# Edge-by-node one-hots of a graph layer on ScalarE, and list loads, a fill and a reduction moved at the seams

## The chip, the cores and the metric

The kernel runs on one core of a Trainium2 chip, as one launch. The metric is the device time of that launch in microseconds (us). A core has TensorE (PE in the profile), VectorE (DVE), ScalarE (ACT), GpSimd (POOL) and SyncE (SP), which run side by side and wait for each other by semaphores, and 16 DMA engines. SBUF is the memory of 128 partitions, PSUM the banks into which TensorE writes.

## What is computed

One layer on 6250 nodes of 256 features. `xn` is x normalised. Two branches are added to x: a graph attention (GNN) with 206,250 edges, and a linear attention over all nodes ("mix"). Then a mixture of four experts follows, whose gates come from a second graph attention ("FFN" graph) over 131,072 drawn edges. Cut to what matters:

```python
# GNN: edges (i, j) = (idx_i, idx_j); 4 heads of 64
Wh = (h @ W.T + b).reshape(N, HEADS, HEAD_DIM)
e = leaky_relu(alpha_src[idx_i] + alpha_dst[idx_j], 0.2)
ex = exp(e - segment_max(e, idx_i)[idx_i])
att = ex / segment_sum(ex, idx_i)[idx_i]
out = segment_sum(att[:, :, None] * Wh[idx_j], idx_i)
...
# whole layer
xn = layernorm(x)
x = x + gnn(xn, edge_index) + mix(xn)
x = x + experts(layernorm(x), gates from the second graph attention)
```

## The kernel before

There are five blocks with barriers between them: `sort_and_project`, `gnn_groups`, `combine`, `ffn_groups_and_experts` and `gate`. No scheduler orders the work. Each engine has a program written out by hand, and semaphores tie the programs together. `m.slots` and `m.weights` are two large SBUF regions that every block divides anew.

**sort_and_project** (to 900 us) builds for each graph a list of edges sorted by destination block. A block is 128 nodes, and there are 49. VectorE sorts by compare and exchange (lines 241 to 249), first along rows in *phases* 1 to 10, then across partitions, for which TensorE turns the keys and ScalarE copies them back. In the *gaps* between, other work goes. Beside the first sort go the projections of x, and beside the second the mix branch in batches of tiles: `front` (TensorE, line 978) multiplies, `mixed_rows` (VectorE, lines 812 to 819) divides, `back` (TensorE and ScalarE, lines 987 to 1000 and 596 to 600) projects and adds. Two tables say after which phase and in which gap a batch stands: `MIXED_AFTER_PHASE` and `MIXED_IN_GAP`. In the phases TensorE does `back` of all batches but the last, and it then does that one ahead of the next `front`. When the second sort is done, `list_pairs` (VectorE) has SyncE store the ranks, GpSimd gather them in pairs (line 496), and makes from them the lanes and the list `ffn_sorted` (lines 782 to 791). After that `least_v` (lines 886 and 1988 to 2026) takes minima and maxima over all nodes, with TensorE and ScalarE in between, and makes the column `v`, which ScalarE stores into the GNN's table (line 618).

**gnn_groups** (900 to 2785 us) goes through the edges in 428 groups of 4 x 128 edges, 4 groups a trip, 107 trips, each group with its own buffer `rows[u]`. SyncE loads the list first (`load`, line 1047), VectorE decodes it and clears the accumulator (`decode`, lines 1050 to 1057). Then, per group k of a trip's four u:
- GpSimd (line 1586) gathers the source rows by an indirect DMA for each 128 edges, into `rows[u]`, as soon as the sums of group k-4 are done. There are 4 gathers for u = 0, and 3 for each other u, whose first 128 rows TensorE fetches instead from a contiguous window (line 1742) and ScalarE copies into place (`move_row`, line 1638). That makes 13 gathers a trip.
- ScalarE also copies the next indices (line 1624) after it has seen the gather land.
- VectorE makes two kinds of one-hot: `one_hot` (edge by node, f32, line 1649), which is the weight side of the sums, and `one_hot_t` (node by edge, bf16, line 1654), with which TensorE spreads node terms to edges (line 1730). It then makes products (line 1672), weights and messages (lines 1678 and 1681) and adds the sums to the accumulator (line 1689).
- TensorE sums the messages by destination (line 1748): `sums(k - 2)` stands behind `terms(k)`, and `terms(k)` waits for the messages of k-2.

**combine** makes the new x, its normalisation and the second table. **ffn_groups_and_experts** does the same as the GNN's loop for the second graph, in 212 groups of 4 gathers (line 1372), with the experts' matrix products (`make`, line 1141, and `contract`, line 1161) and gelus (line 1151) woven in on TensorE and ScalarE. **gate** mixes the experts' rows.

The lines that matter most in the GNN's loop:

```python
eng.tensor_tensor(one_hot[u], lanes_of_block.unsqueeze(1).broadcast_to([P, TG, P]), lanes,
                  ALU.is_equal).then_inc(one_hot_ready, 1)          # 1649, VectorE
...
eng.wait_ge(summed, (i - 1) * U + u + 1)                            # GpSimd, ahead of gathers
```

## Time and profile before

| | us |
|---|---|
| median of 3 runs | 4090.28 |
| these runs | 4085.13 to 4094.89 |
| profiled execution, its own time | 4092.29 |
| its span | 4090.5 |
| busy: TensorE / VectorE / ScalarE / GpSimd | 3381.7 / 2947.0 / 751.7 / 2146.0 |
| GNN's gathers, first to last | 903.9 to 2760.8 |
| second graph's gathers, first to last | 2917.3 to 3984.6 |

The profile is one execution. Its page sums over stages with different limits, so it is read stage by stage below: the windows view for the busy time of each engine, the waits view for who waits for whom, the timeline for what stands next to what. "issue" as a releaser is time in which an engine waited for nothing that the profile shows. Indirect DMAs on GpSimd are recorded while their descriptors are made; the data land later.

### The profile page before, as it was taken

Reading aid. Unit: us, or ns where it says so; the run is one execution under the profiler, and the core shown is the slowest. Engines: PE = TensorE matmul, PEld = TensorE weight load, DVE = VectorE, ACT = ScalarE, POOL = GpSimd, SP = SyncE. Lnnn points to the kernel's source line nnn. Section 1 sums busy time; section 2 is a strip of 40 time slices with the busy share of each in tenths; the row PEclk is TensorE's granted clock in tenths of the full one; section 3 lists DMA queues with packets and bytes.
Section 4 is the critical chain, followed back from the end, with each engine's and each line's share of the span. In section 5 each row is a group of like instructions: output and inputs, shape, how many; then the busy total and the mean of one; then the engine's idle time right before and its main releaser. Section 6 shows DMA issues by size and latency. Waiting matters only on the chain. (4 is left out here: it accounts for less than half of the span.)

```text
span 4090.5 us, 82686 instructions
## 1 busy us (share of the span) xinstructions
PE 3381.7 (83%) x20840; PEld 2605.0 (64%) x20841; DVE 2947.0 (72%) x6957; ACT 751.7 (18%) x2250; POOL 2146.0 (52%) x2264
## 2 busy tenths in 40 slices
PE   2988766728888888888888888885699999999985
PEld 2766555616666666666666666664467677777773
DVE  8988887967878888887888888866445455555547
ACT  5433311201111111111111111105111111111103
POOL 0000000026777777777777777760377777777770
PEclk7988878869999999999999999995699999999967
DMA  3111121136777777777777777782143343333328
GB/s 119 59 35 36 35 68 53 42 65 198 215 208 217 216 214 217 215 218 208 216 217 216 217 216 216 216 178 56 37 66 71 59 71 65 65 66 65 64 50 315
DMA packets 344117, 550.18 MB, mean 135 GB/s; under 512 B 73305, under 2 KB 243248, under 8 KB 343841
## 3 DMA queue, kind: packets, MB, share of 16 engines
q1 hardware_dynamic: 220994, 310.36, 25.4%
q0 software_dynamic: 94192, 208.34, 21.6%
q10 hardware_dynamic: 28782, 29.85, 2.6%
q8 instruction: 50, 0.82, 0.1%
q14 instruction: 99, 0.80, 0.1%
HBM read 492.68 MB, written 55.65 MB: 134 GB/s over the span
## 5 line engine op out<-in xcount | busy, mean ns | idle before, releaser
L1586 POOL DMA_INDIRECT slots<-gnn_table,slots x1391 | 1331.9, 958 | 561.6 <-issue 383.3
L1372 POOL DMA_INDIRECT slots<-ffn_table,slots x848 | 801.1, 945 | 422.7 <-issue 240.5
L1748 PE MATMUL bank<-slots 128*128 128x260 f32 x3424 | 902.8, 409 | 0.3 <-DVE slots L1681 0.3
L1748 PEld LDWEIGHTS bank<-slots 128*128 128x128 f32 x3424 | 647.5, 199 | 88.3 <-DVE slots L1681 0.7
L1730 PE MATMUL four_banks<-terms,slots 128*128 x5136 | 345.0, 170 | 283.4 <-DVE slots L1681 234.3
L1730 PEld LDWEIGHTS four_banks<-terms,slots 128*128 128x128 bf16 x5136 | 271.0, 97 | 476.6 <-issue 404.8
L1681 DVE TENSOR_TENSOR slots<-slots,four_banks 128x1040 f32<-128x1040 f32 x428 | 529.3, 1237 | 14.6
L1742 PE MATMUL four_banks<-weights 128*128 128x272 f32 x1926 | 501.8, 397 | 3.5 <-ACT slots L1638 2.7
L1689 DVE TENSOR_TENSOR acc<-acc,bank 128x260 f32 x856 | 361.8, 423 | 139.1 <-DVE acc L1689 100.5
L1649 DVE TENSOR_TENSOR slots<-four_banks,weights 128x512 f32<-128x512 f32 x428 | 294.4, 688 | 177.8 <-issue 177.8
L1742 PEld LDWEIGHTS four_banks<-weights 128*128 128x128 f32 x1926 | 371.6, 193 | 76.7 <-ACT slots L1638 3.2
L496 POOL DMA_INDIRECT acc<-ffn_ranked,slots x9 | 8.7, 967 | 781.4 <-DMA ffn_ranked<-acc 779.0
L1161 PEld LDWEIGHTS bank<-weights,slots 128*128 128x128 f32 x1568 | 307.1, 196 | 134.9 <-issue 96.0
L1161 PE MATMUL bank<-weights,slots 128*128 128x256 f32 x1568 | 383.8, 389 | 5.0 <-DVE slots L1172 3.8
L1429 DVE TENSOR_TENSOR acc_f<-acc_f,bank 128x20 f32 x848 | 148.9, 176 | 303.4 <-DVE acc_f L1429 160.1
L241 DVE TENSOR_TENSOR acc<-acc 128x512 f32<-128x512 f32 (+2 forms) x352 | 314.0, 892 | 30.6 <-ACT acc L321 19.2
L242 DVE TENSOR_TENSOR acc<-acc 128x512 f32<-128x512 f32 (+2 forms) x352 | 311.7, 886 | 0.0
L1624 ACT COPY slots<-weights 128x4 int32 (+1 forms) x428 | 83.4, 196 | 1014.4 <-DMA slots<-gnn_table,slots 984.2
L1638 ACT COPY slots<-four_banks 128x272 f32<-128x272 f32 x321 | 123.7, 385 | 665.9 <-PE four_banks L1742 665.8
L1491 PE MATMUL bank<-slots 128*128 128x20 f32 x1696 | 236.9, 276 | 7.5 <-DVE acc_f L1429 7.5
L1491 PEld LDWEIGHTS bank<-slots 128*128 128x128 f32 x1696 | 220.1, 203 | 8.1 <-issue 7.7
L1141 PE MATMUL bank<-wide,weights 128*128 (+2 forms) x416 | 209.6, 630 | 0.0
(358 smaller groups left out, 3907.7 us busy)
## 6 DMA issues: line engine op xcount, KB each, us to landing
weights<-gnn_table SPq DMA_DIRECT2D x321, 408.0 KB
slots<-gnn_lanes SPq DMA_DIRECT2D x428, 128.0 KB
slots<-ffn_lanes SPq DMA_DIRECT2D x212, 128.0 KB
expert_rows<-slots SPq DMA_DIRECT2D x48, 512.0 KB
slots<-gnn_table,slots POOLq DMA_INDIRECT x1391
wide<-expert_rows SPq DMA_DIRECT2D x8, 2048.0 KB, 14.4
slots<-ffn_table,slots POOLq DMA_INDIRECT x848
weights<-gnn_offsets SPq DMA_DIRECT2D x107, 96.0 KB
```

The source lines that it names most:

```text
L241: dve.tensor_tensor(to_lo, lo, hi, ALU.min).then_inc(t.step, 1)
L242: dve.tensor_tensor(to_hi, lo, hi, ALU.max).then_inc(t.step, 1)
L1161: last = nc.tensor.matmul(self.ps_y[bank], self.hidden[o][:, c, t * P:(t + 1) * P], self.w2[:, e, c, :], start=c == 0, stop=c == self.FC - 1)
L1372: eng.indirect_dma_start(out=rows[u][:, t, :], out_offset=None, in_=m.table[g], in_offset=bass.IndirectOffsetOnAxis(ap=slot_index[u][:, t: ...
L1491: ins = nc.tensor.matmul(ps_sum[:, t, :], one_hot[u % 2][:, t, :], rows[u][:, t, 0:g.acc], start=True, stop=True)
L1586: eng.indirect_dma_start(out=rows[u][:, t, :], out_offset=None, in_=m.table[g], in_offset=bass.IndirectOffsetOnAxis(ap=slot_index[u][:, t: ...
L1649: eng.tensor_tensor(one_hot[u], lanes_of_block.unsqueeze(1).broadcast_to([P, TG, P]), lanes, ALU.is_equal).then_inc(one_hot_ready, 1)
L1681: eng.tensor_tensor(msg, msg, weight[o].unsqueeze(3).broadcast_to([P, TG, H, W]), ALU.mult).then_inc(messages_ready, 1)
L1689: eng.tensor_tensor(at, at, ps_sum[u % 2][j], ALU.add).then_inc(added, 1)
L1730: last = nc.tensor.matmul(ps_e[o][:, t, :], one_hot_t[o][:, t, :], m.terms[:, bass.ds(b, 1), c, :].rearrange("p o w -> p (o w)"), start=c ...
L1742: last = nc.tensor.matmul(ps_row, source_one_hot[r][:, t, :], windows[t][:, r, :], start=r == 0, stop=r == SPAN - 1)
L1748: last = nc.tensor.matmul(ps_sum[u % 2][t // g.tp], one_hot[u][:, t, :], rows[u][:, t, 0:g.acc], start=t % g.tp == 0, stop=t % g.tp == g.t ...
```

## The change

Six edits:

1. In the GNN's loop ScalarE makes `one_hot`. For each 128 edges it takes Square of (lane of the edge - node number) on 128x128, with the lane as a per-partition bias, then for the group Relu of (1 - square) on 128x512, after a wait on itself. It does so for group k+2 between the move of the fetched row and the wait for the gather of group k. VectorE keeps `one_hot_t` only, and TensorE waits for `one_hot` by a semaphore of its own.
2. The list of the GNN is read back into SBUF by SyncE during the second sort; `gnn_groups` loads none, and VectorE decodes at once.
3. The accumulator (128x13000) is cleared by ScalarE, with Copy of ones and a scale of 0, after its first index copies and ahead of its first one-hots.
4. `least_v` and its inputs stand in `list_pairs` ahead of the wait for the gathered pairs, on TensorE ahead of the turning of the pairs.
5. The mix batches after phases 5 to 9 stand after phases 6 to 10, with 3, 3, 4, 4 and 3 tiles in place of 3, 3, 3, 4 and 4.
6. The second graph's list is loaded in `combine`, into room of its own; the first expert unit's four `make` and gelu steps stand ahead of the loop.

```diff
-MIXED_AFTER_PHASE = {5: 3, 6: 3, 7: 3, 8: 4, 9: 4}
+MIXED_AFTER_PHASE = {6: 3, 7: 3, 8: 4, 9: 4, 10: 3}
...
+            sp.wait_ge(key_values_ready, 4)
+            sp.wait_ge(list_saved, 16)
+            sp.dma_start(m.weights[:, 0:GNN.s * GNN.tp].bitcast(I32), m.sorted[GNN][:, 0:GNN.s * GNN.tp]).then_inc(list_back, 16)
             sp.wait_ge(ranked, 1)
...
+                least_values()
                 dve.wait_ge(pairs_in, 16 * TURNS)
...
+            least_v_products(nc, pe, m, ps_s, least)
             pe.wait_ge(expanded, 1)
...
             last.then_inc(expanded_turned, 1)
-            least_v_products(nc, pe, m, ps_s, least)
...
         for i, (a, b) in enumerate(parts):
-            dve.wait_ge(list_in[i], 16)
+            if g is FFN:
+                dve.wait_ge(list_in[i], 16)
...
-            if i == 0 and g is GNN:
-                step(dve.memset(m.acc[:, :], 0.0))
+            dve.sem_inc(own("lanes_decoded"), 1)
...
         def group(i, u, more):
             if u >= U - BY_PE:
                 move_row(i, u)
+            if more(2):
+                one_hots(i * U + u + 2, (u + 2) % U)
             if more(U):
                 eng.wait_ge(gathered[u], (i + 1) * (16 * len(by_pool(u))))
                 alone(eng)
                 indices(i + 1, u)
+
+        def one_hots(k, u):
+
+            if not isinstance(k, int) or k >= U:
+                eng.wait_ge(summed, k - U + 1)
+            for t in range(TG):
+                ins = eng.activation(one_hot[u][:, t, :], m.iota_n[:, :], ACT.Square, scale=-1.0, bias=lane[:, bass.ds(k * TG + t, 1)])
+            ins.then_inc(apart_ready, 1)
+            eng.wait_ge(apart_ready, k + 1)
+            eng.activation(one_hot[u], one_hot[u], ACT.Relu, scale=-1.0, bias=m.ones[:, 0:1]).then_inc(one_hot_ready, 1)
...
+        eng.activation(m.acc[:, :], m.ones[:, 0:1].broadcast_to([P, (NB + 1) * g.acc]), ACT.Copy, scale=0.0).then_inc(n("acc_zeroed"), 1)
         eng.wait_ge(n("decoded"), 2)
+        eng.wait_ge(n("lanes_decoded"), 2)
+        one_hots(0, 0)
+        one_hots(1, 1)
         loop(eng, group, peel_first=True)
...
-            eng.tensor_tensor(one_hot[u], lanes_of_block.unsqueeze(1).broadcast_to([P, TG, P]), lanes,
-                              ALU.is_equal).then_inc(one_hot_ready, 1)
...
         def sums(k, u):
+            eng.wait_ge(one_hot_ready, k + 1)
             eng.wait_ge(messages_ready, k + 1)
...
+        for u in range(U):
+            x.make(eng, nc, 0, 0, 0, u)
         loop(eng, group)
...
+            sp.dma_start(ffn_list, m.sorted[FFN][:, 0:FFN.fits]).then_inc(ffn_list_in, 16)
             sp.wait_ge(table_ready, 1)
```

ScalarE at the start of the GNN's block. L1624 (L1644 in the changed kernel) copies indices, L1638 (L1670) moves a fetched row. Before:

```order
L1624 COPY slots<-weights 128x4 x5
L1638 COPY slots<-four_banks 128x272
L1624 COPY slots<-weights 128x4
L1638 COPY slots<-four_banks 128x272
L1624 COPY slots<-weights 128x4
```

And changed:

```order
L1644 COPY slots<-weights 128x4 x4
L1674 ACTIVATE acc<-ones 128x13000
L1661 ACTIVATE slots<-iota_n,weights 128x128 x4
L1664 ACTIVATE slots<-slots,ones 128x512
L1661 ACTIVATE slots<-iota_n,weights 128x128 x4
L1664 ACTIVATE slots<-slots,ones 128x512
L1661 ACTIVATE slots<-iota_n,weights 128x128 x4
L1664 ACTIVATE slots<-slots,ones 128x512
L1644 COPY slots<-weights 128x4
L1670 COPY slots<-four_banks 128x272
```

The clearing and the one-hots of three groups now stand ahead of the first move of a fetched row, and one group's one-hots ahead of each later one.

VectorE after the second sort, where L782 to L791 make lanes and list from the gathered pairs, and L1993 on is `least_v`. Before:

```order
L778 CAST ffn_blocks_of<-acc 1x288
L782 TENSOR_SCALAR acc<-acc 128x1152
L783 TENSOR_TENSOR acc<-acc,slots 128x1152
...
L791 TENSOR_SCALAR acc<-four_banks 128x1152
L886 TENSOR_REDUCE narrow<-h2 1x1
L887 TENSOR_SCALAR narrow<-narrow 1x1
L1993 TENSOR_REDUCE small<-att 128x4
```

And changed, where L795 is the former L782:

```order
L790 CAST ffn_blocks_of<-acc 1x288
L777 TENSOR_REDUCE narrow<-h2 1x1
L778 TENSOR_SCALAR narrow<-narrow 1x1
L2027 TENSOR_REDUCE small<-att 128x4
...
L795 TENSOR_SCALAR acc<-acc 128x1152
L796 TENSOR_TENSOR acc<-acc,slots 128x1152
```

The whole of `least_v` stands ahead of the first instruction that needs the pairs.

## Rows read from the trace of the kernel before

**Rows 1.** Windows view, one stretch: busy PE, PEld, DVE, ACT, POOL; clock; DMA share; GB/s.
```profile
...
1000.00:1500.00 500.00, 437.18 (x2862) 341.76 (x2860) 403.07 (x902) 56.07 (x204) 362.01 (x379) 0.97 0.74 215
...
```

**Rows 2.** Waits view, 1000 to 2700 us: who waited for what, us, times, longest.
```profile
...
POOL slots L1586 <- issue: 357.1, 1164, 1.3
...
PE four_banks L1730 <- DVE slots L1681: 208.1, 179, 2.0
...
POOL slots L1586 <- PE bank L1748: 103.0, 106, 2.1
...
DVE acc L1689 <- PE bank L1748: 22.1, 29, 1.3
...
```

**Rows 3.** Groups by line and shape: count, busy us, mean ns, idle before.
```profile
...
L1586 POOL DMA_INDIRECT slots<-gnn_table,slots x1391 | 1331.9, 958 | 561.6 <-issue 383.3 <-PE bank L1748 135.9 <-ACT slots L1624 42.3
...
L1649 DVE TENSOR_TENSOR slots<-four_banks,weights 128x512 f32<-128x512 f32 x428 | 294.4, 688 | 177.8 <-issue 177.8
...
L1638 ACT COPY slots<-four_banks 128x272 f32<-128x272 f32 x321 | 123.7, 385 | 665.9 <-PE four_banks L1742 665.8
...
L553 ACT ACTIVATE slots<-slots 128x512 f32<-128x512 f32 x49 | 31.0, 632 | 0.0
...
L2290 ACT ACTIVATE slots<-ident,gates 128x128 f32<-128x128 f32 x72 | 22.9, 390 | 21.7 <-issue 10.8 <-PE bank L2326 4.6 <-ACT acc L2295 2.3
...
```

**Rows 4.** Timeline of the gather loop: start, length, engine, line, idle before.
```profile
...
1512.12 2.00 PE L1748 MATMUL bank<-slots 128*128 128x260 f32 x8
...
1513.95 1.54 PE L1742 MATMUL four_banks<-weights 128*128 128x272 f32 x6
...
1514.89 0.94 POOL L1586 DMA_INDIRECT slots<-gnn_table,slots  x1 [0.75 <-PE bank L1748]
...
1517.47 1.54 PE L1742 MATMUL four_banks<-weights 128*128 128x272 f32 x6
...
```

**Rows 5.** Timeline after the sort; last line: the DMA view (KB, us to landing).
```profile
...
870.38 0.76 DVE L782 TENSOR_SCALAR acc<-acc 128x1152 int32<-128x1152 int32 x1 [13.21 <-DMA acc<-ffn_ranked,slots]
...
878.27 0.26 DVE L886 TENSOR_REDUCE narrow<-h 1x1 f32<-1x128 f32 x1
...
886.10 0.38 ACTq L618 DMA_DIRECT2D gnn_table<-v  x1
...
889.20 0.57 DVE L2025 TENSOR_TENSOR terms<-att,terms 128x392 bf16<-128x392 f32 x1
...
ffn_sorted<-acc SPq DMA_DIRECT2D x1, 576.0 KB, 2.8
```

**Rows 6.** Timeline at the start of the gather block.
```profile
...
900.19 0.80 SPq L1047 DMA_DIRECT2D weights<-gnn_sorted  x2
...
905.04 10.89 DVE L1057 MEMSET acc<- 128x13000 f32 x1 [2.77 <-issue]
...
928.60 1.24 DVE L1681 TENSOR_TENSOR slots<-slots,four_banks 128x1040 f32<-128x1040 f32 x1
...
933.84 0.94 POOL L1586 DMA_INDIRECT slots<-gnn_table,slots  x1 [12.74 <-PE bank L1748]
```

**Rows 7.** Windows view of one microsecond after the sort.
```profile
...
895.00:896.00 1.00, 0.00 (x0) 0.00 (x0) 0.00 (x0) 0.00 (x0) 0.00 (x0) 0.50 0.35 4
...
```

**Rows 8.** Timeline of VectorE in the second sort.
```profile
...
607.83 0.17 DVE L812 TENSOR_SCALAR slots<-four_banks 128x8 f32<-128x8 f32 x1 [1.04 <-PE four_banks L978]
...
670.88 0.40 DVE L248 SCALAR_TENSOR_TENSOR acc<-acc 128x128 f32<-128x128 f32 x1 [1.90 <-ACT acc L321]
...
684.20 0.17 DVE L812 TENSOR_SCALAR slots<-four_banks 128x8 f32<-128x8 f32 x1 [10.73 <-PE four_banks L978]
...
```

**Rows 9.** Second graph: waits view, 2930 to 3980 us, then timeline of its start.
```profile
POOL slots L1372 <- issue: 236.5, 766, 2.0
...
2915.86 0.18 DVE L1449 TENSOR_SCALAR slots<-weights 128x16 int32<-128x16 int32 x1 [9.75 <-DMA weights<-ffn_sorted]
...
2917.25 0.94 POOL L1372 DMA_INDIRECT slots<-ffn_table,slots  x1 [155.51 <-ACT slots L1379]
...
```

More of the change, by code:

```diff
@@ L1067, in gnn_groups, with far_dve @@
     near, far = groups_near(nc, m, GNN, own, index, lane), groups_far(nc, m, GNN, own, index, lane)
+    def far_dve(dve):
+        dve.memset(m.acc[:, :], 0.0).then_inc(own("acc_zeroed"), 1)
+        dve.wait_ge(own("acc_zeroed"), 1)
+        far["dve"](dve)
     with nc.Block() as block:
@@ L1071, in _ @@
         def _(sp):
-            load(sp)
             either(m, sp, near["sp"], far["sp"])
@@ L1086, in _ @@
             decode(dve)
-            either(m, dve, near["dve"], far["dve"])
+            either(m, dve, near["dve"], far_dve)
         @block.tensor
@@ L1293, in ffn_near @@
     index, lane = lists["index"].bitcast(I32), lists["lane"].bitcast(BF16)
-    lane_room = x.scratch.bitcast(I32)[:, 0:g.fits]
+    lane_room = x.lane_room.bitcast(I32)
     parts = [(0, U * TG), (U * TG, g.fits)]
@@ L1309, in ffn_near @@
     ps_sum = m.ps[0][:, 0:TG * g.acc].rearrange("p (t w) -> p t w", t=TG)
-    list_in, decoded, list_step = [n(f"list_in{i}") for i in range(2)], n("decoded"), n("list_step")
+    decoded = n("decoded")
     indexed, gathered = n("indexed"), [n(f"gathered{u}") for u in range(U)]
@@ L1354, in group @@
                           ).then_inc(lanes_in[u], 16)
-        for i, (a, b) in enumerate(parts):
-            eng.dma_start(index[:, a:b], m.sorted[g][:, a:b]).then_inc(list_in[i], 16)
         loop(eng, group)
@@ L1386, in group @@
                 indices(i + 1, u)
-            if is_unit(i):
+            if is_unit(i) and (not isinstance(i, int) or i):
                 x.gelu(eng, i, q, q % 2, u)
@@ L1499, in group @@
                 sums(k - 2, (u - 2) % U)
-            if is_unit(i):
+            if is_unit(i) and (not isinstance(i, int) or i):
                 x.make(eng, nc, i, j, q, u)
@@ L1503, in group @@
                 x.contract(eng, nc, i - 1, (q + 3) % NE, (q + 1) % 2, u)
+        for u in range(U):
+            x.make(eng, nc, 0, 0, 0, u)
         loop(eng, group)
@@ L2056, in combine @@
                + [("halves", NB * 6), ("den", NB * H), ("mean", NB), ("var", NB), ("room", NB), ("w_gat", 2 * K), ("att", 2 * K)])
+    ffn_list, _ = Experts.list_room(m)
+    assert sum(v.shape[1] for v in s.values()) <= NE * FC + NE * D + 2 * FC * Experts.ST * P
     w_gat, halves = s["w_gat"].rearrange("p (k n) -> p k n", k=2), s["halves"].rearrange("p (b n) -> p b n", b=NB)
```

48 lines of the change are left out of this document (28 added, 20 removed).

## The prediction

> **What bounds the kernel now.** I read the windows view first, to see which engine is full in which stage, then the waits view of the longest stage, then the timeline of one trip and of the seams. The longest stage is the GNN's loop of gathers, 904 to 2785 us. In 500 us of it VectorE is busy for 403, TensorE for 437 and GpSimd for 362, which looks as if GpSimd had room [rows 1]. It has little. Its 379 gathers are 29.15 trips of 13, so a trip of four groups takes 17.15 us. A gather is recorded at 0.958 us [rows 3], and about 0.30 more passes before the next even when nothing is waited for: 357.1 us in 1164 cases between 1000 and 2700 us [rows 2]. GpSimd then waits 106 times, 103.0 us in all, for TensorE's sums [rows 2], which free the buffer that a gather fills. The usual 0.30 is inside each of these, so the real waiting is 103.0 - 106 x 0.30 = 71 us of 1700, or 0.72 us a trip. **GpSimd alone would need 16.4 us a trip.**
>
> TensorE waits 208.1 us in that stretch, 2.1 a trip, for VectorE's messages [rows 2]: alone it needs 17.15 - 2.1 = 15.05. VectorE waits only 22.1 us for sums [rows 2], 0.2 a trip; the rest of its idle time is its own (loads of block numbers, its own semaphores), so it needs 16.9 alone. So VectorE leads, GpSimd is 3% behind it and TensorE 11%. That order is the base of the forecast.
>
> **The loop of gathers.** The change takes L1649, the edge-by-node one-hots, from VectorE: 0.688 us a group [rows 3], 2.75 a trip. VectorE's need falls from 16.9 to 14.2. The next bound is not TensorE's 15.05 but GpSimd's 16.4, which the change doesn't touch. Of a possible 2.75 us a trip, 0.72 arrives. Over 1000 to 2700 us that is 71 us. Before 1000 us a few such waits more are worth 3. From 2700 us on I count nothing, since there the transfers are late by themselves. I leave 5 us for waits that stay, because gathers land unevenly. **Minus 69 us**; bounds 55 (a quarter of the waits stay) and 94 (all go, and each gather also falls from its mean of 0.958 to the 0.94 of [rows 4]: 13 x 0.018 x 99 = 23 more).
>
> For this the buffer's own cycle must fit into 16.4 us: sums, wait, three gathers of 1.25, 2 to 3.4 us of landing, products, messages, terms and sums. From the sums at 1512.12 to the gather at 1514.89 [rows 4] it is 2.8 with the sums in it; with 3.5 of gathers, 2.8 of landing, 2 of VectorE and 1 of terms about 13. That leaves 3 us.
>
> **ScalarE's new work.** No row has Square with a pointer as bias on 128x128. The nearest is L2290 with a pointer as scale, 0.390 us; four in a row start about 0.30 apart, 1.3 us together. Relu on 128x512 is nearest to L553's Exp, 0.632 [rows 3]. With a wait on itself of 0.1 to 0.26 the one-hots of a group cost 2.1 us; if every Square took its full 0.39 and a register step beside it 0.2, 3.2. To this come the index copy (0.2) and in three of four groups the move of L1638, 0.385 [rows 3]. A trip is 4 x 2.1 + 0.8 + 1.2 = 10.4 us, at worst 14.8, under 16.4. Queued behind the one-hots on ScalarE is the move of the fetched row, for which TensorE's next fetch waits. The one-hots begin when sums end, about where a fetch starts, and fetches start 3.5 apart (1513.95 and 1517.47 [rows 4]) or more. ScalarE then needs 2.1 + 0.2 + 0.4 + 0.3 of latencies = 3.0: it fits, with half a microsecond over. At the upper end it is 4.1, which delays two fetches a trip by 0.6; TensorE's 15.05 would become 16.3, still not the bound. I take 2.1 and zero cost.
>
> A rule speaks against this edit. The Trainium skill ("ScalarE: Activation LUTs", Rules for kernel authors) wants relu and other simple arithmetic on VectorE, not on ScalarE. By that page's cost of an ACTIVATE (280 ns + 0.833 ns per element, 93 ns of overlap) the five would be an estimated 1.9 to 2.0 us, about three times what VectorE takes; the rule holds for the instruction, and the sum would be the same, as ScalarE waits for most of a trip.
>
> **The sort of the second graph.** A batch of three tiles moves from after phase 5 to after phase 10. There VectorE waits 1.90 us for keys to come back [rows 8], and the batch's 1.7 hide in it. Phase 6 no longer finds its batch late: 1.04 us and two shorter ones of 0.7 [rows 8]. In the first gap VectorE waits 10.73 us for TensorE, which first does the four tiles left from phase 9 [rows 8]; three remain, so a quarter of it goes. 1.7 + 2.2 + 2.5 = **minus 6.4** (3 to 9).
>
> **The seam before the gathers.** Now, after the sort, VectorE idles 13.21 us for the pairs and resumes at 870.38; its list ends at 878.27; then comes the chain of least values, 7.8 us until the column v is stored at 886.10 [rows 5]. That store has 48-byte pieces, and its queues are still busy at 895 to 896 us [rows 7]. The next block starts at 900.19 [rows 6], 4.3 later. In the changed kernel the chain of 11.5 us (to its last cast) runs in the 13.21 of idleness; its store goes out near 865 and lands by 875. The last thing is then the store of the second list, issued at 878.4 and 2.8 in landing [rows 5]: 881.2 + 4.3 = 885.5 instead of 900.2. If v's small packets hold up the pairs by 1 us, 13.5 are left: **minus 13.5** (9 to 15). The list read back on SyncE stands behind a wait for the key values and ahead of the store of the ranks; both come early in the second sort, long before its ranks, so the wait costs nothing.
>
> **The start of the gathers.** The list is in SBUF already and VectorE no longer clears 10.89 us of accumulator [rows 6]. But the clearing goes to ScalarE, ahead of its first one-hots. For 13000 columns no ACT row exists: the rise from L1638 (272 columns) to L553 (512) gives 1.03 ns a column, that from L2290 (128) 0.63, so 8 to 13.5 us; I take the middle, 11. Counted on the clock of before: index copies to 902, clearing to 913, one-hots of three groups to 919.5, then the move of the first fetched row at 920.3. For it VectorE's products of group 1 wait, and its messages of group 0 stand behind those: 920.8 instead of 928.60; so the first gather that waits for sums comes at 926.0 instead of 933.84 [rows 6]. Half of what VectorE gains is given back on ScalarE: **minus 8** (5 to 11).
>
> **The second graph.** There GpSimd is full already: 236.5 us between gathers in 766 cases [rows 9] is 0.309 each, and 848 x (0.945 + 0.309) = 1063 of the 1068 us that they take. The four matrix products and gelus done before the loop take 8 us from TensorE, which is not the bound. What counts is that VectorE need not wait for the list at 2915.86, so gathers start 1.7 before 2917.25 [rows 9], and a few waits. **Minus 4** (1 to 9).
>
> **The sum.** 69 + 6.4 + 13.5 + 8 + 4 = 101 us off the profiled execution's own 4092.3 (span 4090.5, 1.8 around it) is 3991; that execution lies 2 us over the median of 4090.3, so I say **3989 us**.
>
> **Rivals.**
> - *ScalarE's order.* The move of the fetched row comes late behind the one-hots, and TensorE waits for it instead of for messages. For it speaks how little is over (0.5 us), against it that even the upper price doesn't reach 16.4. The loop then gains 0 to 40: 4018 to 4058. Chance 0.12.
> - *VectorE alone was the limit.* By the busy shares [rows 1] GpSimd has 28% free; if gathers could close up, TensorE's 15.05 would bind: 2.1 x 104 = 218 us in the loop, 3840. Against it stand the 0.30 us in 1164 unwaited cases [rows 2]. Chance 0.03. The Trainium skill ("Perfetto Trace Analysis", Identifying the Most-Contended Engine) takes occupancy as the measure for GpSimd too, which would point this way.
> - *Slower.* ScalarE becomes the bound in the loop, if each Square with its register step costs far more than L2290. ScalarE fills a trip of 17.15 when the one-hots of a group cost 3.8; with 32 us won elsewhere the whole is slower from 3.9 on, 0.78 a Square. At 4.2 a trip is 18.8: 1.65 x 104 - 32 = +140, 4230. Chance 0.04.
> - *Nothing to measure:* ScalarE between the two, and the seams' gain eaten up. Chance 0.01.
>
> **How the numbers follow.** The forecast has 0.80, with its own range of 3955 to 4020. The range that should hold 8 times in 10 also takes in the better half of the first rival: 3950 to 4030. About 0.2%, 8 us, is what a measurement of this kernel can tell from no change. Faster 0.95, same 0.01, slower 0.04.
>
> **What would show it.** In the changed profile gathers should follow each other every 1.25 us, with under 15 us of excess waits for sums between 1000 and 2700; a trip 16.4 to 16.5; VectorE should wait for gathered rows or sums, ScalarE be busy 10 to 11 us a trip. The next block after the sort should start some 20 us earlier, and VectorE's first messages come 20 after its first decode. I am wrong if ScalarE's move ends TensorE's waits, if the gap between gathers isn't 0.30, or if gathers themselves grow longer.

## The result, and the profile after

The changed kernel takes 4043.04 us (median of 4 runs, 4031.02 to 4047.22). The kernel before, run beside it, takes 4088.76 us (4085.13 to 4094.89). The ratio is 0.9884, with a 95% interval of 0.9865 to 0.9903. It is faster, by 1.2%, but less than half of the 101 us forecast arrived (46 us), and the time lies above the upper end of the range, 4030 us. The profiled execution took 4042.61 us (span 4040.8).

Where the rest stayed away is seen by cutting both profiled spans at the same events. These are the timeline's rows for GpSimd, first of the kernel before, then of the changed kernel (the first gather of pairs after the sort; the first gather of the loop; the first that waits for sums; the last of the loop; the first of the second graph). Of before, rows 6 already hold 933.84 and rows 9 hold 2917.25.

```profile
857.12 1.16 POOL L496 DMA_INDIRECT acc<-ffn_ranked,slots  x1 [778.99 <-DMA ffn_ranked<-acc]
...
903.90 0.94 POOL L1586 DMA_INDIRECT slots<-gnn_table,slots  x1 [35.64 <-ACT slots L1624]
...
2760.80 0.95 POOL L1586 DMA_INDIRECT slots<-gnn_table,slots  x1 [0.30 <-issue]
```

```profile
846.01 1.16 POOL L500 DMA_INDIRECT acc<-ffn_ranked,slots  x1 [768.52 <-DMA ffn_ranked<-acc]
...
880.82 1.71 POOL L1606 DMA_INDIRECT slots<-gnn_table,slots  x1 [23.54 <-ACT slots L1644]
...
904.10 0.94 POOL L1606 DMA_INDIRECT slots<-gnn_table,slots  x1 [6.41 <-PE bank L1782]
...
2716.77 0.95 POOL L1606 DMA_INDIRECT slots<-gnn_table,slots  x1 [0.30 <-issue]
...
2869.18 1.22 POOL L1389 DMA_INDIRECT slots<-ffn_table,slots  x1 [151.47 <-ACT slots L1396]
```

| stretch | before | after | won | forecast |
|---|---|---|---|---|
| start to the first gather of pairs (sort) | 857.1 | 846.0 | 11.1 | 6.4 |
| to the first gather of the loop (seam) | 46.8 | 34.8 | 12.0 | 13.5 |
| to the first gather that waits for sums (start) | 29.9 | 23.3 | 6.7 | 8 |
| to the last gather of the loop | 1827.0 | 1812.7 | 14.3 | 69 |
| to the first gather of the second graph | 156.5 | 152.4 | 4.0 | in the 4 |
| the rest | 1173.3 | 1171.6 | 1.6 | in the 4 |

The stretches add up to the 49.7 us by which the spans differ. Everything outside the loop came to 35.4 us where 31.9 had been forecast. The loop alone gave 14 in place of 69.

Next the windows view of the loop in the changed kernel. The columns are those of rows 1.

```profile
1000.00:1500.00 500.00, 449.72 (x2917) 356.30 (x2917) 341.73 (x805) 277.98 (x806) 368.36 (x387) 0.93 0.75 220
1500.00:2000.00 500.00, 452.29 (x2873) 360.36 (x2873) 335.08 (x790) 268.94 (x790) 362.51 (x381) 0.91 0.73 215
2000.00:2500.00 500.00, 452.01 (x2871) 359.92 (x2870) 333.29 (x790) 268.97 (x790) 363.32 (x382) 0.90 0.74 216
```

VectorE is relieved as planned: 335 us of 500 where it had 403 [rows 1]. ScalarE has 269. Yet GpSimd starts 381 gathers where it had started 379, so a trip takes 17.06 us and not 16.4. What moved the other way is the third column from the end: the granted clock is 0.90 to 0.93 where it was 0.97 [rows 1], and TensorE is busy 452 us where it was 437, with the same matrix products. The groups view of the whole span says on which (the first line is of the kernel before, the others of the changed kernel):

```profile
L1748 PE MATMUL bank<-slots 128*128 128x260 f32 x3424 | 902.8, 409 | 0.3 <-DVE slots L1681 0.3
...
L1606 POOL DMA_INDIRECT slots<-gnn_table,slots x1391 | 1326.5, 954 | 533.9 <-issue 340.5 <-PE bank L1782 124.8 <-ACT slots L1644 68.6
L1782 PE MATMUL bank<-slots 128*128 128x260 f32 x3424 | 985.2, 438 | 1.5 <-DVE slots L1714 1.5
L1661 ACT ACTIVATE slots<-iota_n,weights 128x128 f32<-128x128 f32 x1712 | 546.8, 390 | 786.1 <-PE bank L1782 785.8 <-issue 0.3
...
L1664 ACT ACTIVATE slots<-slots,ones 128x512 f32<-128x512 f32 x428 | 309.0, 722 | 14.2
```

A product of the sums (L1782, L1748 before) takes 438 ns; before it was 409. A gather is 954 ns [958 in rows 3]. The waits view, 1000 to 2700 us, answers rows 2 (the first line is once more of the kernel before):

```profile
DVE weights L1662 <- PE four_banks L1742: 18.3, 91, 0.2
...
ACT slots L1661 <- PE bank L1782: 735.5, 393, 4.1
POOL slots L1606 <- issue: 316.2, 1037, 0.4
...
DVE acc L1722 <- PE bank L1782: 196.3, 181, 1.8
PE four_banks L1763 <- DVE slots L1714: 168.0, 112, 2.6
...
POOL slots L1606 <- PE bank L1782: 106.7, 119, 4.2
...
DVE weights L1695 <- PE four_banks L1775: 55.6, 87, 0.7
...
PE four_banks L1775 <- ACT slots L1670: 2.7, 2, 2.3
```

GpSimd still waits 106.7 us for sums (103.0 before); less the usual 0.30 in each of the 119 that is 71 us, as much as before. VectorE's wait for TensorE's fetch, ahead of its source one-hots, grew from 0.2 to 0.65 us a trip. VectorE waits 196.3 us for sums where it waited 22.1. TensorE still waits for messages, 168.0 us (208.1 before). ScalarE is held up by TensorE and holds up nobody: TensorE waited for its move of the fetched row twice, 2.7 us in all.

One trip shows how these hang together. Timeline of TensorE in the changed kernel, then of VectorE, then of GpSimd:

```profile
1509.37 1.54 PE L1775 MATMUL four_banks<-weights 128*128 128x272 f32 x6
...
1511.58 1.99 PE L1782 MATMUL bank<-slots 128*128 128x260 f32 x8
1515.15 1.04 PE L1763 MATMUL four_banks<-terms,slots 128*128 x12 [1.58 <-DVE slots L1714]
1516.07 3.52 PE L1782 MATMUL bank<-slots 128*128 128x260 f32 x8
```

```profile
1511.04 1.14 DVE L1695 TENSOR_SCALAR weights<-weights 128x384 f32<-128x384 bf16 x3 [0.65 <-PE four_banks L1775]
...
1513.12 0.18 DVE L1705 TENSOR_TENSOR slots<-slots,four_banks 128x32 f32<-128x32 f32 x1
...
1513.71 1.24 DVE L1714 TENSOR_TENSOR slots<-slots,four_banks 128x1040 f32<-128x1040 f32 x1
```

```profile
1520.37 0.95 POOL L1606 DMA_INDIRECT slots<-gnn_table,slots  x1 [0.89 <-PE bank L1782]
```

The windows view of one microsecond inside the slow sums (the clock is the third column from the end):

```profile
1517.00:1518.00 1.00, 1.00 (x3) 0.79 (x3) 0.97 (x3) 0.00 (x0) 0.71 (x1) 0.50 0.73 208
```

Once a trip VectorE waits 0.65 us for TensorE's last fetch (ends at 1510.9), since the source one-hots of the next trip (L1695) stand in its list there; then come the adding, the products and at last the messages (L1714). For these TensorE waits 1.58 us. It had worked for 16 us without a break. Its next sums take 3.52 us and not 2.00: the granted clock between 1517 and 1519 is 0.50, the lower of the two levels (1.2 GHz and not 2.4). GpSimd, whose buffer these sums free, waits 0.89 (0.30 of it the usual gap). I took all such groups of sums off the timeline between 1000 and 2700 us. In the changed kernel 85 of 398 took more than 2.4 us, 81 of them next after a wait of more than 1.4 us, of which there were 89. The kernel before had such a wait too, once in each of 99 trips (1.86 us in most), but only 25 of its 397 groups were slow, all of them next after it. Two of its trips, 17 us apart, one without slow sums and one with:

```profile
1507.05 0.99 PE L1730 MATMUL four_banks<-terms,slots 128*128 x12 [1.86 <-DVE slots L1681]
1507.90 2.00 PE L1748 MATMUL bank<-slots 128*128 128x260 f32 x8
...
1519.29 0.94 PE L1730 MATMUL four_banks<-terms,slots 128*128 x12 [0.28 <-DVE slots L1681]
...
1523.96 1.00 PE L1730 MATMUL four_banks<-terms,slots 128*128 x12 [1.86 <-DVE slots L1681]
1524.82 3.38 PE L1748 MATMUL bank<-slots 128*128 128x260 f32 x8
```

Between about 1320 and 1490 us the changed kernel has no wait over 1.3 us and one slow group of sums (at 1396), at a mean clock of 0.99. TensorE's timeline there:

```profile
1460.84 0.94 PE L1763 MATMUL four_banks<-terms,slots 128*128 x12 [0.92 <-DVE slots L1714]
1461.68 1.99 PE L1782 MATMUL bank<-slots 128*128 128x260 f32 x8
1464.56 1.03 PE L1763 MATMUL four_banks<-terms,slots 128*128 x12 [0.89 <-DVE slots L1714]
```

Its waits are split in two of 0.9, and a trip takes 16.4 us on the mean of the stretch. So the loop can run as forecast, and mostly doesn't.

### The profile page after: what moved, and what is told of

Same layout as the page of the kernel before. It is cut to its first block and busy times, and to the rows that moved or that the text cites. A ratio compares the mean times of both kernels' runs of the same rounds, so it can differ in the third digit from the quotient of the medians.

```text
span 4040.8 us, 87134 instructions
## 1 busy us (share of the span) xinstructions
PE 3407.9 (84%) x20840; PEld 2650.4 (66%) x20841; DVE 2675.9 (66%) x6527; ACT 1545.5 (38%) x4391; POOL 2141.8 (53%) x2264
## 3 DMA queue, kind: packets, MB, share of 16 engines
q1 hardware_dynamic: 220706, 310.36, 25.6%
## 5 line engine op out<-in xcount | busy, mean ns | idle before, releaser
L1782 PE MATMUL bank<-slots 128*128 128x260 f32 x3424 | 985.2, 438 | 1.5 <-DVE slots L1714 1.5
L1661 ACT ACTIVATE slots<-iota_n,weights 128x128 f32<-128x128 f32 x1712 | 546.8, 390 | 786.1 <-PE bank L1782 785.8
L1782 PEld LDWEIGHTS bank<-slots 128*128 128x128 f32 x3424 | 702.9, 216 | 111.0 <-issue 1.9
L1714 DVE TENSOR_TENSOR slots<-slots,four_banks 128x1040 f32<-128x1040 f32 x428 | 529.3, 1237 | 14.7
L1763 PEld LDWEIGHTS four_banks<-terms,slots 128*128 128x128 bf16 x5136 | 252.5, 97 | 358.7 <-issue 283.7
L1763 PE MATMUL four_banks<-terms,slots 128*128 x5136 | 309.3, 170 | 206.7 <-DVE slots L1714 189.8
L1664 ACT ACTIVATE slots<-slots,ones 128x512 f32<-128x512 f32 x428 | 309.0, 722 | 14.2
L1396 ACT COPY slots<-weights 128x4 int32 (+1 forms) x212 | 41.1, 195 | 673.1 <-DMA slots<-ffn_table,slots 657.6
L1687 DVE TENSOR_SCALAR slots<-slots 128x512 bf16<-128x512 bf16 x428 | 159.1, 372 | 197.1 <-PE four_banks L1763 148.6
L1509 PEld LDWEIGHTS bank<-slots 128*128 128x128 f32 x1696 | 221.2, 204 | 8.3 <-issue 7.9
## 6 DMA issues: line engine op xcount, KB each, us to landing
wide<-expert_rows SPq DMA_DIRECT2D x8, 2048.0 KB, 14.3
```

Source lines behind the costliest of these rows:

```text
L1509: ins = nc.tensor.matmul(ps_sum[:, t, :], one_hot[u % 2][:, t, :], rows[u][:, t, 0:g.acc], start=True, stop=True)
L1661: ins = eng.activation(one_hot[u][:, t, :], m.iota_n[:, :], ACT.Square, scale=-1.0, bias=lane[:, bass.ds(k * TG + t, 1)])
L1714: eng.tensor_tensor(msg, msg, weight[o].unsqueeze(3).broadcast_to([P, TG, H, W]), ALU.mult).then_inc(messages_ready, 1)
L1763: last = nc.tensor.matmul(ps_e[o][:, t, :], one_hot_t[o][:, t, :], m.terms[:, bass.ds(b, 1), c, :].rearrange("p o w -> p (o w)"), start=c ...
L1782: last = nc.tensor.matmul(ps_sum[u % 2][t // g.tp], one_hot[u][:, t, :], rows[u][:, t, 0:g.acc], start=t % g.tp == 0, stop=t % g.tp == g.t ...
```

## The experiments

My theory (A in the expectations): the low clock behind the long wait holds the loop, as each slow group of sums makes GpSimd late, and the lateness keeps the long wait in place. Rivals: B, ScalarE's work or its order holds it; C, the cycle of buffers and landings holds it, and the clock is only seen. Unless a diff says otherwise, it is against the changed kernel.

**e1, e2, e4, e5: where the loop's gain went.** e1 makes the edge-by-node one-hots on VectorE again:

```diff
-            if more(2):
-                one_hots(i * U + u + 2, (u + 2) % U)
...
         def node_one_hots(k, u, arrivals):
+            eng.tensor_tensor(one_hot[u], lanes_of_block.unsqueeze(1).broadcast_to([P, TG, P]), lanes,
+                              ALU.is_equal).then_inc(one_hot_ready, 1)
```

> The changed kernel with the edge-by-node one-hots of the gather loop made by VectorE again, as before; all edits at the seams, the sort and the second graph stay. What the ScalarE edit is worth by itself is the difference to 4043. Theory A (the seams gave what was forecast, and the loop gave only what the traces show, about 14 us up to its last gather): 4057, range 4050 to 4062; the granted clock in the loop back at 0.97. The forecast's own division (loop 69, the rest 32) would be 4058 as well if the rest held, so this run mostly tests the size of the rest. If instead the ScalarE work costs time in the loop and seams won more than 32: below 4043.

Measured 4079.55 us (4062.61 to 4086.6, 10 runs), ratio 0.9962 (0.9945 to 0.998). This is above the range: all other edits together give 0.4%, some 16 us, not 32. Its profile shows where. The first gather that waits comes 25.7 us earlier than before (908.1), but a trip takes 17.25 us where it took 17.13, with 29 slow groups of sums in 394. From that gather to the loop's last it is 1843 us where it was 1827, so the loop ate a good part of what the seams gave; why its trips are longer than before is open. Set against e1, the ScalarE edit was worth some 32 us in the changed kernel (0.9962 against 0.9884), more than the 14 us of the table.

e2 fills TensorE's long wait with spare products:

```diff
             word = next_word(eng, i, u, word)
+            if u == 0 and (not isinstance(k, int) or k):
+                for _ in range(8):
+                    nc.tensor.matmul(spare, m.iota_n[:, :], m.iota_n[:, :], start=True, stop=True)
             terms(k, u, word)
```

> The changed kernel, in which TensorE does 8 spare matmuls of 128x128 (into an unused bank) once a trip, just before the terms of the trip's first group, where it otherwise waits 1.6 us for messages. Theory A (the low granted clock that follows that wait makes the next sums take 3.4 us instead of 2.0, GpSimd waits for them, and the pattern repeats; without it a trip takes 16.5 as between 1400 and 1490 us): sums at 2.0 in nearly all cases, clock in the loop above 0.97, trip 16.5, 4043 - 0.55 x 104 = 3986 (3975 to 4000), although TensorE does more. Theory B (ScalarE's work or its place in the order holds the loop, or its writes slow the other engines): unchanged or slower, 4040 to 4060. Theory C (the cycle of buffers and landing times holds it at 17.05, and the clock only shows in TensorE's busy time): 4043.

e4 moves the source one-hots on VectorE:

```diff
-            if u == 0 and more(U):
-                source_one_hots(i + 1)
             add(k, u, word)
             if more(2):
                 products(k + 2, (u + 2) % U, i + 1 + (u + 2) // U)
+            if u == 1 and more(U):
+                source_one_hots(i + 1)
```

> The changed kernel, in which VectorE makes the next trip's three source one-hots (1.14 us, with 0.5 to 0.65 us of waiting for TensorE's fetch ahead of them) after the products of the trip's second group instead of ahead of the adding of the first. By the trace they stand in the chain of VectorE before the messages for which TensorE waits 1.6 us. Theory A (clock after the long wait): the wait shrinks below 1.0, sums stay at 2.0, trip 16.5, 3986 (3975 to 4005). Theory B (ScalarE): 4040 to 4045. Theory C (buffers and landing): some gain by the shorter chain but not to 16.5: 4020 to 4043.

e5 makes the one-hots of the first four groups alone. All later sums use these again, and don't wait for new ones, so the kernel leaves out that part of the computation:

```diff
-            if more(2):
-                one_hots(i * U + u + 2, (u + 2) % U)
+            if isinstance(i, int) and i == 0 and u < 2:
+                one_hots(u + 2, u + 2)
...
         def sums(k, u):
-            eng.wait_ge(one_hot_ready, k + 1)
+            if isinstance(k, int) and k < U:
+                eng.wait_ge(one_hot_ready, k + 1)
             eng.wait_ge(messages_ready, k + 1)
```

> The changed kernel, in which ScalarE makes edge-by-node one-hots for the first four groups alone, and the sums of all later groups use those again (that part of the computation is left out, so the sums go to wrong nodes within a block). ScalarE's work in the loop falls from about 9.5 us a trip to 2. Theory A (clock): nothing changes for TensorE, VectorE and GpSimd, so 4043 (4030 to 4048) and the clock at 0.91. Theory B (ScalarE's order or its writes hold the loop): 3980 to 4000 with a clock that recovers because waits for ScalarE vanish. Theory C (buffers): 4043.

e2 took 3988.12 us (3981.34 to 3990.76), e4 3983.33 (3979.03 to 3986.2), e5 4058.28 (4055.23 to 4060.93). The windows view from 1500 to 2000 us, of e2, of e4 and of e5:

```profile
1500.00:2000.00 500.00, 475.79 (x3494) 398.52 (x3493) 351.20 (x826) 290.54 (x826) 379.06 (x398) 0.99 0.77 225
```

```profile
1500.00:2000.00 500.00, 458.37 (x2994) 349.04 (x2993) 350.94 (x827) 296.41 (x823) 379.07 (x398) 1.00 0.77 225
```

```profile
1500.00:2000.00 500.00, 450.69 (x2887) 359.82 (x2883) 334.38 (x792) 55.41 (x206) 361.87 (x381) 0.90 0.73 216
```

e2 is the plainest of them. TensorE does more (the 8 spare products took 1.95 us a trip, twice what I had reckoned, and cover the long wait: between 1000 and 2500 us TensorE waits 70 us for messages where it waited 145, and never more than 1.2), nothing else is changed, and the loop runs with 398 gathers in 500 us, 16.33 us a trip; up to 2600 us no gap between gathers exceeds 0.4 us. Slow groups of sums fall to 7 of 404, and 55 us are gone. As TensorE was given more work and nobody less, that shows the low clock as the cause in the changed kernel, against C. That the lateness in turn keeps the long wait in place is argued and not shown. e4 comes to the same without spare work: its clock is 1.00 in this stretch, with 8 slow groups of 405 between 1000 and 2700. e5 takes away nearly all that ScalarE had been given: 55 us of work for 269, and the trips stay at 17.08, with 99 slow groups in 397. That ends B. Why e5 is 15 us slower than the changed kernel isn't settled; some 5 us lie ahead of the loop, and it has no quick stretch like the one up to 1490.

The Trainium skill ("TensorE: Matmul & The Clock Gate", A second HAM failure mode: psum-queue depth-cycling) tells of a kernel in which TensorE, cycling through its PSUM queue, idles briefly and often between groups of matmuls, and its clock goes to and fro between half and full. The clock here does the like, 0.50 and 1.00 by turns, but the idleness is another: one wait of 1.6 us for VectorE in a trip of 17.

**e6 to e9: the other terms, and the kernel before.** e6, e7 and e8 are against e4. e6 stores v later, e7 undoes the step at the seam, e8 the table.

```diff
             act.wait_ge(least[4], 1)
+            act.wait_ge(pairs_in, 16 * TURNS)
             act.dma_start(m.table[GNN].rearrange("(b p) w -> p b w", p=P)[:, :, GNN.acc:], m.v[:, :, :]).then_inc(v_saved, 16)
```

> The kernel e4 (changed kernel, source one-hots late; 3983 us), in which the store of the column v waits until the pairs have landed. In the changed kernel the pairs are issued by 857.3 and used at 866.4, 9.1 us later, with v's small packets in the same queues; before it was 870.4 after 868.3, 2.1 later. Theory: v's packets hold up the pairs by 7 us; with the wait the pairs come 6 to 7 us earlier and v still lands (12 us) before the second list: 3976.5 (3974 to 3979). Rival: the pairs are late for another reason (their reads meet the store of keys): 3983. Rival: v now lands last and the block starts no earlier: 3981 to 3985.

```diff
-                least_values()
                 dve.wait_ge(pairs_in, 16 * TURNS)
...
                     list_pairs()
+                    least_values()
...
-            least_v_products(nc, pe, m, ps_s, least)
             pe.wait_ge(expanded, 1)
...
             last.then_inc(expanded_turned, 1)
+            least_v_products(nc, pe, m, ps_s, least)
```

> The kernel e4 with the least values computed and the column v stored last after the sort, as before the change. By the forecast this step is worth 13.5 us: 3997. By the traces the stretch from VectorE's resumption after the pairs to the first gather shrank from 33.5 to 14.4 us, while the pairs came 6.7 us later by v's packets: worth 12.4, 3996 (3992 to 3999).

```diff
-MIXED_AFTER_PHASE = {6: 3, 7: 3, 8: 4, 9: 4, 10: 3}
+MIXED_AFTER_PHASE = {5: 3, 6: 3, 7: 3, 8: 4, 9: 4}
```

> The kernel e4 with the mix batches after sort phases 5 to 9 as before the change, not 6 to 10. The forecast priced this step at 6.4 us (3 to 9): 3990. In the profiled run the first gather of pairs came 11.1 us earlier than before (846.0 against 857.1), but first gathers of other runs with the new table came 5 to 6 us later than there, which leaves 5 to 6: 3988 to 3989. Rival: the order of the batches makes no difference and the scatter between executions is all: 3983.

e9 is the kernel before with e4's one edit (its diff is e4's).

> The kernel before the change, with one edit: VectorE's three source one-hots stand after the products of the trip's second group (the edit of e4). Tells whether e4's 60 us come from the shorter chain alone. Theory A (the gain of e4 is the kept clock together with VectorE's freed time): here VectorE stays the bound with 16.9 us a trip, so at most 0.25 x 104 = 26 us can be had, from the quarter of trips whose sums ran slow: 4075 (4062 to 4090), clock above 0.98. Theory C (the chain alone was the limit): 50 to 60 us also here, 4030 to 4040.

e7 took 3994.57 us (3988.52 to 3998.16) and e8 3992.75 (3988.78 to 3996.85). Against e4's 3983.33 and, measured again, 3985.18 that is about 10 and 8 us. Both sizes are rough: e4 was not timed beside them, and one and the same kernel (e12 and e15 below) came out 10 us apart in two sets. The traces agree with both. From the first gather of pairs to the first of the loop e7 needs 46.5 us and e4 36.2. The first gather of pairs comes at 854 on the mean of the four profiles with the old table (850.5 to 857.1) and at 848.3 in the thirteen with the new one (844.4 to 852.5).

e6 took 3981.87 us (3980.02 to 3985.56), no difference that could be told. The traces show what it traded. VectorE's first step on the pairs in the changed kernel, with the DMA view's line for the store of the second list (KB, us to landing), and then the same in e6, with its first step of the next block:

```profile
866.41 0.76 DVE L795 TENSOR_SCALAR acc<-acc 128x1152 int32<-128x1152 int32 x1 [8.82 <-DMA acc<-ffn_ranked,slots]
...
ffn_sorted<-acc SPq DMA_DIRECT2D x1, 576.0 KB, 2.8
```

```profile
858.36 0.76 DVE L796 TENSOR_SCALAR acc<-acc 128x1152 int32<-128x1152 int32 x1 [1.90 <-DMA acc<-ffn_ranked,slots]
...
875.90 0.17 DVE L1062 TENSOR_SCALAR weights<-weights 128x16 int32<-128x16 int32 x1 [9.57 <-PEq L191]
...
ffn_sorted<-acc SPq DMA_DIRECT2D x1, 576.0 KB, 8.0
```

v's small packets do hold up the pairs, by 7 us: from the last gather of pairs to that step it is 10.1 us, and 3.1 in e6. Freed of them the pairs are early, but now v's packets meet the store of the second list. It takes 8.0 us to land and not 2.8, and lands last: by the DMA view v's queue moves its last packets before 870 us, the list's queue is busy until about 874, and the next block starts at 875.90. From the first gather of pairs to there it is 31.0 us in e6 and 34.1 in e4, so of the 7 us about 3 are left.

e9 was the surprise: 4009.39 us (3996.59 to 4011.04), ratio 0.9805 (0.9785 to 0.9825), 79 us below before, where I had allowed 4062 at best. The windows view of e9, and VectorE's one-hots at the same place of two trips in the kernel before and in e9:

```profile
1500.00:2000.00 500.00, 452.20 (x2996) 350.96 (x2994) 420.00 (x951) 58.38 (x214) 377.80 (x399) 1.00 0.77 226
```

```profile
1499.71 0.69 DVE L1649 TENSOR_TENSOR slots<-four_banks,weights 128x512 f32<-128x512 f32 x1 [1.01 <-issue]
...
1508.59 0.69 DVE L1649 TENSOR_TENSOR slots<-four_banks,weights 128x512 f32<-128x512 f32 x1 [0.67 <-issue]
...
1516.63 0.69 DVE L1649 TENSOR_TENSOR slots<-four_banks,weights 128x512 f32<-128x512 f32 x1 [1.02 <-issue]
```

```profile
1505.72 1.26 DVE L1662 TENSOR_SCALAR weights<-weights 128x384 f32<-128x384 bf16 x3
1506.90 0.68 DVE L1649 TENSOR_TENSOR slots<-four_banks,weights 128x512 f32<-128x512 f32 x1
...
1515.01 0.69 DVE L1649 TENSOR_TENSOR slots<-four_banks,weights 128x512 f32<-128x512 f32 x1 [1.06 <-issue]
...
1530.93 0.69 DVE L1649 TENSOR_TENSOR slots<-four_banks,weights 128x512 f32<-128x512 f32 x1 [1.00 <-issue]
```

Before, 16.92 us lie between the same points of two trips, with two stops of "issue" at the places where VectorE's list loads a word of block numbers. In e9 the source one-hots stand ahead of the second load and run while it is made; that stop of 0.67 us is gone, and so is the wait of 0.2 us for the fetch. Now 15.92 us lie between. VectorE, still making every one-hot itself, is then quicker than GpSimd, and the trip is GpSimd's: 399 gathers, 16.3 us. TensorE's waits are short too (4 slow groups of sums in 409), so e9 has both gains in one, and doesn't tell how much each gave. e11 below holds the clock alone.

**e10 to e13: how much filling, and which part of e4.** e10 is against e2:

```diff
-                for _ in range(8):
+                for _ in range(2):
```

> As e2, with 2 spare matmuls a trip instead of 8 (about 0.25 us instead of 1). The wait of 1.65 us would shrink to about 1.4. In the changed kernel the few waits between 1.2 and 1.5 were followed by slow sums in 1 of 2 cases and waits below 1.2 in 2 of 9. If the low clock depends on the length of the wait: slow sums in about half of the trips, a trip near 16.7, 4010 to 4030. If any spare matmul in the wait is enough: 3988. If the amount of TensorE's work only matters: no better than 4043.

e11 is against the kernel before:

```diff
+            if u == 0 and (not isinstance(k, int) or k):
+                eng.wait_ge(moved, i * BY_PE)
+                for _ in range(8):
+                    nc.tensor.matmul(spare, m.iota_n[:, :], m.iota_n[:, :], start=True, stop=True)
             terms(k, u, word)
```

> The kernel before the change with the 8 spare matmuls of e2 at the same place (in the unused end of the fetch's bank, after a wait for the last move of a fetched row that is long done). Theory A': before the change the trip is held by VectorE's own chain at 16.9, and the clock adds a quarter of a trip's 1.5 us now and then (17.13 on the mean): 17.13 falls to 16.92, 4090 - 22 = 4068 (4060 to 4078), no slow sums. If the low clock held the loop before as it does after: 4010. If the clock had no part: 4089.

e12 is e1 with e4's edit, and e13 is against e4:

```diff
-            if u == 1 and more(U):
+            if u == 0 and more(U):
                 source_one_hots(i + 1)
```

> e1 (one-hots on VectorE, all other edits) with the source one-hots late. Tells what the ScalarE one-hots are worth once VectorE's order is mended: e9 has trips of 16.32 us with the one-hots on VectorE, e4 16.35 with them on ScalarE, both with GpSimd never waiting. Theory: the ScalarE edit is then worth nothing, this kernel equals e4: 3983 (3975 to 3990). Rival: VectorE is nearly full in e9 (84%), so ScalarE's help still shows: 3995 to 4005.

> e4 with the source one-hots one step earlier: after the products of the trip's first group, not of the second, so again ahead of the messages for which TensorE waits (their 1.14 us are still in that chain, but the adding and products stand ahead of them, and the wait for TensorE's fetch is gone). If it is the chain before the messages that makes TensorE's long wait: 1.1 us of it remain, waits of about 1.2 to 1.6 and slow sums return in many trips: 4000 to 4040. If only the wait for the fetch ahead of them mattered: 3983.

e10 took 3994.18 us (3989.25 to 4009.63), below its range. The profiled execution is the slowest of them, with 45 slow groups of 403 and trips of 16.65 us. Its waits come down to 1.1 and 1.2 us in most trips. Of 67 waits between 1.05 and 1.4 us 40 were followed by slow sums, of 22 between 0.9 and 1.05 one:

```profile
1503.69 0.61 PE L1793 MATMUL four_banks<-iota_n 128*128 128x128 f32 x4
1505.42 1.02 PE L1764 MATMUL four_banks<-terms,slots 128*128 x12 [1.12 <-DVE slots L1715]
1506.32 2.90 PE L1783 MATMUL bank<-slots 128*128 128x260 f32 x8
```

So the filling works by degrees. e11 took 4066.14 us (4061.19 to 4070.64) where 4068 was expected: one slow group of sums in 402, and trips of 16.90. Before the change VectorE's 16.9 did hold the loop, and the clock cost some 24 us on top (16 to 33 by the interval of the ratio). e13 took 3981.46 us (3973.51 to 3984.36), like e4. Its one-hots are again ahead of the messages, only the wait for the fetch is gone, and the trip is 16.36. So the 1.1 us of work in the chain did no harm where VectorE doesn't stand still for the fetch. TensorE waits for messages no less in all than in the changed kernel (184 us between 1000 and 2700, 168 there), but in 184 waits and not in 112, mostly of 0.8 to 1.1 us: the wait is split, as in the quick stretch up to 1490. 19 groups of sums in 404 are slow, and up to 2600 us GpSimd waits once, by 0.5 us.

e12 took 3974.04 us (3968.88 to 3977.91), just under its range and 9 less than e4 with the ScalarE edit left out. As the two were not timed side by side I ran them again together, as e14 (e4) and e15 (e12), with e16 (e15 and e6's wait).

> e4 once more (ScalarE one-hots, all edits, source one-hots late), beside e15 on the same chip. By e4's profile GpSimd's first gather that waits for sums waits 7.17 us at the start of the loop, since TensorE's first sums and VectorE's first products stand behind ScalarE's clearing of the accumulator and one-hots; in e12 it waits 1.16. If that is the whole difference, e14 is 6 to 9 us above e15: 3983 against 3975. Rival: the ScalarE edit is worth nothing in either direction: within 3 us of e15.

> e12 once more (one-hots on VectorE, all other edits, source one-hots late), beside e14: 3975 (3970 to 3980), 6 to 9 us below e14 if ScalarE's work costs at the loop's start alone and gives nothing in the loop, where GpSimd's gathers are back to back in both.

> e15 with the store of the column v after the pairs have landed (the edit of e6). In e6 the pairs were used at 1.90 us after VectorE was ready instead of 10.15, but v then landed last, and from the first gather of pairs to the decoding of the list it took 31.0 us against 34.1 in e4 and 32.7 in the changed kernel. So 2 to 3 us: 3972 to 3973. Rival: no difference, 3975.

e14 took 3985.18 us (3983.21 to 3990.44), e15 3983.86 (3971.99 to 3985.97), e16 3980.33 (3975.95 to 3982.74). The ratios are 0.9748, 0.9734 and 0.9733, each within 0.0013. The three can't be told apart. I had expected e15 at 3975, 6 to 9 us below e14; that didn't come. With VectorE's order mended the ScalarE edit is worth nothing that could be told. The start of the loop is a little slower with it (23.3 us from the first gather to the first that waits, 18.5 in e15), but in these two profiles e15 loses 7.5 us before the second graph (157.7 against 150.2 us from the last gather of the first to the first of the second), a stretch that scatters from 149 to 158 us over all profiles. That the edit is worth nothing agrees with the rule of the Trainium skill that the prediction weighed ("ScalarE: Activation LUTs", Rules for kernel authors), to leave such arithmetic on VectorE: with VectorE's order mended, breaking the rule brings nothing, and costs nothing either. In the changed kernel, where VectorE's order was as before, the same edit brought some 32 us.

e15 and e16 beat both kernels: by 2.7% the one before, and by some 1.5% the changed kernel, beside which they were not timed.

## Why the prediction was wrong

- **What bounds the kernel: right in its numbers.** VectorE 16.9 us a trip (e11: 16.90). GpSimd alone 16.4 (e2, e4, e9, e12: 16.32 to 16.37 between 1000 and 2600 us). But 16.9 was no need of VectorE's work: about 1 us of it came from where its source one-hots stood (e9: 15.92).
- **The loop of gathers, minus 69: the step that failed.** It went from "VectorE's need falls" straight to "the next bound is GpSimd's 16.4", by adding up what each engine needs alone. Two things were not in that sum. TensorE and VectorE wait for each other once a trip (the fetch for the source one-hots, the messages for the terms); relieving VectorE left TensorE's wait at 1.6 us, from 1.86, and let VectorE wait 0.65 us for the fetch, from 0.2. And TensorE's pace was taken as given: I called 15.05 its need, and a clock of 0.97 was in the row I quoted. In the changed kernel 85 of 398 groups of sums ran slow in place of 25 of 397, at a granted clock of 0.50 in the trip looked at, and 14.3 us arrived. With the clock held (e2) the loop gives what was forecast: 77.5 us from the first gather that waits to the last. That the whole then takes 3988 where 3989 was said is in part luck, as the loop gave 8 more than its term and the rest 5 less. (The upper bound adds up to 97 with its 3 us from before 1000, not to 94.)
- **The buffer's own cycle.** I gave it about 13 us and 3 us of room; the terms as written add up to 12.1 and leave 4.3. In the trip shown the sums took 1.5 us longer and the gather waited 0.6 beyond its usual gap, so with TensorE's wait of 1.58 us in it less than 1 us was over. TensorE's standing still for messages was not in the cycle.
- **ScalarE's new work: right.** Four Squares and the Relu were put at 2.1 us and took 2.0 (1.28 and 0.72); TensorE waited for the moved row twice between 1000 and 2700 us. The rival of ScalarE's order gave a range, 4018 to 4058, that holds the measured time, but its mechanism is not what happened, and e5 rules it out.
- **The sort, minus 6.4:** about 8 by e8, 6 by the profiles. (From its rows the terms are 1.7, 2.4 and 2.7, which makes 6.8.)
- **The seam, minus 13.5:** about 10 by e7, 12.0 by the profile. v's packets hold up the pairs by 7 us and not by 1; but from VectorE's resuming with the pairs to the first gather it is now 14.4 us (866.41 to 880.82) where it was 33.5 (870.38 to 903.90), 19 less and not 14.7, which makes up for most of it.
- **The start, minus 8:** 6.7. **The second graph, minus 4:** 4.0 ahead of its first gather, none in its 848 gathers, as they were full already, and 1.6 after them. As the stretch ahead of that gather takes from 149 to 158 us in other profiles, the 4.0 isn't shown to be the edit's.
- **The signs I named** were that ScalarE's move ends TensorE's waits, that the gap between gathers isn't 0.30, or that gathers grow longer. None of the three came. What I said the loop would look like failed: 71 us of excess waits for sums in place of under 15, and trips of 17.06 in place of 16.4 to 16.5. The sign that came, the granted clock, was not on the list.
- **The other rivals.** VectorE alone as the limit (3840) is out: in e2 and e4 GpSimd waits for nobody up to 2600 us and still needs 16.35, at 76% busy. ScalarE as the bound is out by its 736 us of waiting for sums.

Open is why a shorter long wait was followed by slow sums far more often: in 25 of 99 trips before, in 81 of 89 after. TensorE's work had a break of 0.28 us some 3 us ahead of the long wait before, and none for 15 us in the changed kernel. e1 and e5 go the same way: e1 has the break in nearly all trips and slow sums after 29 of 99 long waits, e5 has none and slow sums after all 98. No run changes the break alone.

## What to carry to other kernels

Needs of engines taken one by one give the bound only where no two of them wait for each other in the same trip: look for an instruction that stands in an engine's list ahead of what another engine waits for, and itself waits for that engine. Moving it adds no work, though it can shift a wait: in e4 TensorE's fetch waits for the late one-hots, 25.6 us in 45 cases, which costs nothing as GpSimd is the bound. Here one moved line gave more (79 us, e9) than all the edits of the change (46). Before a gain is forecast for a loop in which TensorE waits once a trip for another engine, price its work at both clock levels, and see whether the lower one would make it the bound.

## What the runs showed of the hardware

I had not expected that adding products could make a kernel 55 us faster (e2 against the changed kernel), nor that the granted clock could fall behind one wait of 1.6 us in a trip of 17 (in 81 of 89 trips of the changed kernel, though behind 1.86 us in only 25 of 99 before). 8 products of 128x128 in f32 took 1.95 us, recorded as 16, as much as 8 of 128x260, recorded as 8.
